# The first unit of the expert stage made of rounded products, with the router's product inside it

### What does this kernel compute?

```python
def _moe_forward(x, Wg, W1, W2, W3):        # x 256 x 128, E = 8 experts, H = 352, TOPK = 2
    logits = xt @ Wg.T
    scores = jax.nn.softmax(logits, axis=-1)
    w, idx = jax.lax.top_k(scores, TOPK)
    w = w / (w.sum(axis=-1, keepdims=True) + 1e-20)
    cw = jnp.zeros((T, E), xt.dtype).at[jnp.arange(T)[:, None], idx].add(w)
    h = jax.nn.silu(jnp.einsum('td,ehd->teh', xt, W1)) * jnp.einsum('td,ehd->teh', xt, W3)
    out = jnp.einsum('teh,edh->ted', h, W2)
    y = jnp.einsum('te,ted->td', cw, out)
...
x = _layernorm(x + _L1_ffn_ref(x, L1_ffn_Wg, L1_ffn_W1, L1_ffn_W2, L1_ffn_W3), axis=-1)
```

### What does the change do?

The first expert's weights are rounded in full, its first 128 lanes too. Out of PSUM each half of x is first copied rounded, as x_high, then as x3T; the remainder x_low comes in two halves. The first unit consists of six products of rounded operands: four that need x_high alone, then the router's product, then the two with x_low. The idle products ahead write bank 3 instead of bank 0.

```diff
--- before.py
+++ after.py
@@ -50,7 +50,7 @@
 
 def rounded(e):
 
-    return slice(e * W13 + (P if e == 0 else 0), (e + 1) * W13)
+    return slice(e * W13, (e + 1) * W13)
 
 
 LN_EPS = 1e-5
@@ -85,7 +85,7 @@
             z_dve z_one z_act r2_p r2 stats2 std2 std3 rstd2 rstd3 xc x2 x2T_p x2T qk_p norms_p slots_p vg_p values
             gates squares lanes_high keys_high lanes_low norms_high norms slots_act slots_dve d_p u u_act dist logd
             w product inverse halves w_pool avT_p avT av_p rden1 o0 o oT_p oT out_p xb1 stats4 std4 rstd4 x3
-            x3T_p x_high x_low x3T logits1_p logits1 chain1 shifted1 exp1 picked1 cw w_high w_high_dve
+            x3T_p x_high_act x_high_dve x_low x3T logits1_p logits1 chain1 shifted1 exp1 picked1 cw w_high w_high_dve
             w_low w_dve gu_p silu h down_p y stats5 std5 rstd5 stored result""".split()
         s = {n: c.enter_context(nc.semaphore("s_" + n)) for n in names}
 
@@ -477,6 +477,7 @@
 
 
             act.wait_ge(s["x3T_p"], 1)
+            nc.scalar.activation(x_high[:, 0:P], x3T_banks[0][:, 0:P], ACT.Copy).then_inc(s["x_high_act"], 1)
             nc.scalar.activation(x3T[:, 0:P], x3T_banks[0][:, 0:P], ACT.Copy).then_inc(s["x3T"], 1)
 
             for u in range(UNITS):
@@ -729,11 +730,13 @@
 
 
             dve.wait_ge(s["x3T_p"], 2)
+            nc.vector.tensor_copy(x_high[:, P:SEQ], x3T_banks[1][:, 0:P]).then_inc(s["x_high_dve"], 1)
             nc.vector.tensor_copy(x3T[:, P:SEQ], x3T_banks[1][:, 0:P]).then_inc(s["x3T"], 1)
+            dve.wait_ge(s["x_high_dve"], 1)
+            nc.vector.tensor_tensor(x_low[:, P:SEQ], x3T_banks[1][:, 0:P], x_high[:, P:SEQ].bitcast(F32), ALU.subtract
+                                    ).then_inc(s["x_low"], 1)
             dve.wait_ge(s["x3T"], TILES)
-            nc.vector.tensor_copy(x_high[:], x3T[:]).then_inc(s["x_high"], 1)
-            dve.wait_ge(s["x_high"], 1)
-            nc.vector.tensor_tensor(x_low[:], x3T[:], x_high[:].bitcast(F32), ALU.subtract).then_inc(s["x_low"], 1)
+            nc.vector.tensor_tensor(x_low[:, 0:P], x3T[:, 0:P], x_high[:, 0:P].bitcast(F32), ALU.subtract).then_inc(s["x_low"], 1)
             r = route[1]
             dve.wait_ge(s["logits1_p"], 1)
             nc.vector.tensor_copy(r["logits"][:].rearrange("p t e -> p (t e)"), logits_bank[:, 0:TILES * E]
@@ -978,11 +981,27 @@
             for t in range(TILES):
                 pe.wait_ge(s["x3"], t + 1)
                 turn(x3T_banks[t], x3, t).then_inc(s["x3T_p"], 1)
-            keep_busy(BUSY[13], 0)
+            def product(u, weights, moving, opens=False):
+
+                n = size_of(u)
+                for i in range(2):
+                    out = gu_banks[u % 4][0:n, i * SEQ:(i + 1) * SEQ]
+                    last = mm(out, weights[:, columns_of(u)[i]], moving[:], start=opens and i == 0, stop=False,
+                              skip_group_check=True)
+                return last
+
+            keep_busy(BUSY[13], 3)
+            pe.wait_ge(s["w_low"], 1)
+            pe.wait_ge(s["x_high_act"], 1)
+            pe.wait_ge(s["x_high_dve"], 1)
+            product(0, gate_high, x_high, opens=True)
+            product(0, gate_low, x_high)
             pe.wait_ge(s["x3T"], TILES)
             for t in range(TILES):
                 last = mm(logits_bank[:, t * E:(t + 1) * E], x3T[:, t * P:(t + 1) * P], w_router[:, 1, :], start=True, stop=True)
             last.then_inc(s["logits1_p"], 1)
+            pe.wait_ge(s["x_low"], TILES)
+            product(0, gate_high, x_low).then_inc(s["gu_p"], 1)
 
             def three(out, weights, moving):
 
@@ -991,11 +1010,9 @@
                 mm(out, w_h, m_l[:], start=False, stop=False)
                 return mm(out, w_l, m_h[:], start=False, stop=True)
 
-            for u in range(UNITS + DOWN):
+            for u in range(1, UNITS + DOWN):
                 if u < UNITS:
                     n = size_of(u)
-                    if u == 1:
-                        pe.wait_ge(s["x_low"], 1)
                     if u % NCH == 0:
                         pe.wait_ge(s["w_low"], u // NCH + 1)
                     if u >= 4:
@@ -1003,10 +1020,7 @@
                     for i in range(2):
                         lanes = columns_of(u)[i]
                         out = gu_banks[u % 4][0:n, i * SEQ:(i + 1) * SEQ]
-                        if u == 0:
-                            last = mm(out, gate_raw[:, lanes], x3T[:], start=True, stop=True)
-                        else:
-                            last = three(out, (gate_high[:, lanes], gate_low[:, lanes]), (x_high, x_low))
+                        last = three(out, (gate_high[:, lanes], gate_low[:, lanes]), (x_high, x_low))
                     last.then_inc(s["gu_p"], 1)
                 if u >= DOWN:
                     v = u - DOWN
```

### What did one profiled run look like?

The page is one execution under the profiler, slowest core; times in us unless marked ns, Lnnn a source line. Parts: engine busy times, 40 slices in busy tenths (PEclk is TensorE's granted clock), DMA queues, the critical chain, the costliest instruction groups (busy, mean ns, idle before and its releaser), DMA issues.

```text
span 95.2 us, 1651 instructions; the slowest of 8 cores (94.7 to 96.0 us)
## 1 busy us (share of the span) xinstructions
PE 82.6 (87%) x594; PEld 70.7 (74%) x594; DVE 65.2 (69%) x197; ACT 57.9 (61%) x91; POOL 27.3 (29%) x30
## 2 busy tenths in 40 slices
PE   3989997999499589969999887999999999999900
PEld 3969896559347378569966446899999999999800
DVE  4333666598795999999999985685636437337570
ACT  0586396769978989899999921723333333333610
POOL 5002500000049999968990000057000000000000
PEclk9999999999999955555599999999999999999999
DMA  1999999999300000000000000000000000000001
GB/s 23 89 286 250 289 359 334 348 321 359 139 5 0 0 0 3 0 7 0 0 0 0 0 0 7 0 0 0 0 0 0 10 0 0 0 0 0 0 0 55
DMA packets 2949, 6.87 MB, mean 72 GB/s; under 512 B 573, under 2 KB 1725, under 8 KB 2814
## 3 DMA queue, kind: packets, MB, share of 16 engines
q1 hardware_dynamic: 2510, 6.24, 21.0%
q10 hardware_dynamic: 432, 0.54, 3.2%
HBM read 6.65 MB, written 0.13 MB: 71 GB/s over the span
## 4 chain that ended last, share of the span: by engine, by line
PE 54%; DVE 28%; ACT 6%; issue 6%; DMA 3%; DVEq 0%; ACTq 0%
PE bank L1022 12%; DVE sb_w L649 8%; PE bank L791 6%; PE bank L990 6%; PE bank L992 6%; PE bank L991 6%; PE bank L848 4%; DVE sb_product L684 3%; DMA sb_x<-x 3%; PE bank L940 2%; PE bank L794 2%; DVE sb_inverse L686 1%; DVE sb_slots L643 1%; ACT L404 1%; DVE sb_stats L496 1%
## 5 line engine op out<-in xcount | busy, mean ns | idle before, releaser
L791 PE MATMUL bank<-sb_idle_high 128*128 128x256 f32 x138 | 24.0, 333 | 2.3 <-DVE sb_idle_high L506 1.6
L791 PEld LDWEIGHTS bank<-sb_idle_high 128*128 128x128 f32 x138 | 21.7, 236 | 3.5 <-DVE sb_idle_high L506 1.6
L487 ACT ACTIVATE sb_silu<-bank 128x256 f32<-128x256 f32 (+1 forms) x24 | 9.2, 383 | 18.7 <-PE bank L992 16.8
L768 DVE TENSOR_TENSOR sb_h<-bank,sb_silu 128x256 f32<-128x256 f32 (+1 forms) x24 | 10.2, 423 | 12.1 <-PE bank L1022 8.7
L333 POOL TENSOR_TENSOR sb_gate_low<-sb_gate_raw,sb_gate_high 128x704 fp32r<-128x704 f32 (+1 forms) x8 | 12.9, 1666 | 16.7 <-DVE sb_gate_high L627 16.7
L990 PE MATMUL bank<-sb_x_high,sb_gate_high 128*128 128x256 f32 (+1 forms) x46 | 14.8, 323 | 0.0
L1022 PE MATMUL bank<-sb_w_down,sb_h 128*128 128x128 f32 (+1 forms) x96 | 14.5, 275 | 0.0
L992 PE MATMUL bank<-sb_x_high,sb_gate_low 128*128 128x256 f32 (+1 forms) x46 | 12.9, 280 | 0.0
L991 PE MATMUL bank<-sb_x_low,sb_gate_high 128*128 128x256 f32 (+1 forms) x46 | 12.9, 280 | 0.0
L1022 PEld LDWEIGHTS bank<-sb_w_down,sb_h 128*128 128x128 f32 (+1 forms) x96 | 12.6, 190 | 0.2 <-DVE sb_h L768 0.2
L438 ACT ACTIVATE sb_w<-sb_w 128x1024 f32<-128x1024 f32 x8 | 8.1, 1055 | 0.8 <-DVE sb_w L649 0.5
(11 more groups left out here) (196 smaller groups left out, 134.9 us busy)
## 6 DMA issues: line engine op xcount, KB each, us to landing
sb_gate_raw<-w_gate_up SPq DMA_DIRECT2D x4, 704.0 KB, 10.9
sb_w_down<-w_down SPq DMA_DIRECT2D x1, 1536.0 KB, 18.2
sb_w_exp<-w_exp SPq DMA_DIRECT2D x1, 512.0 KB, 9.2
sb_rows<-rows ACTq DMA_DIRECT2D x1, 264.0 KB, 7.0
sb_sel_norms_raw<-sel_norms SPq DMA_DIRECT2D x1, 260.0 KB
sb_w_qkvg<-w_qkvg ACTq DMA_DIRECT2D x1, 256.0 KB, 5.7
sb_sel_lanes_raw<-sel_lanes SPq DMA_DIRECT2D x1, 256.0 KB, 7.7
sb_x<-x SPq DMA_DIRECT2D x1, 128.0 KB, 3.1
```

Of the source, the lines that this page charges most:

```text
L487: nc.scalar.activation(silu[u % RING][0:n, :], gu_banks[u % 4][0:n, 0:SEQ], ACT.Silu).then_inc(s["silu"], 1)
L768: nc.vector.tensor_tensor(h[u % RING][0:n, :], gu_banks[u % 4][0:n, SEQ:2 * SEQ], silu[u % RING][0:n, :], ALU.mult).then_inc(s["h"], 1)
L791: mm(bank[at][:, 0:SEQ], idle_high[:, 0:P], idle_high[:], start=True, stop=True)
```

### What were the times without the change?

| | us |
|---|---|
| median of 3 runs | 103.53 (98.08 to 103.59) |
| profiled execution, its own time | 98.0 |
| its span on the eight cores | 94.7 to 96.0 |

### What was expected?

The prediction took TensorE to set the pace where the change acts. Its terms summed as -0.27 + 0.25 = about 0, so likeliest 98.0 us, the profiled execution's level, with a range of 97.4 to 103.7 us.

### Faster or slower?

New time over old: 1.036, so slower.

| | before | after |
|---|---|---|
| median, us | 98.61 (6 runs) | 101.56 (6 runs) |
| ratio, undisturbed runs | | 1.036, 95% interval 1.029 to 1.043 |
| profiled execution, its own time | 98.0 | 102.31 |
| its span on the eight cores | 94.7 to 96.0 | 96.3 to 100.6 |

The change made the kernel slower by 3.6%, about 3.5 us. In many executions, those of the kernel before too, some cores are granted a clock near 0.81 and the time is near 103 us whatever the kernel; the two medians hold such executions, while the ratio and all that follows leave them out.

A forecast was written before the change was run, and what follows sets the result against it.

The forecast's parts named there:

- strongest way to slower: Head of the expert stage: router and choice of experts another 0.2 to 0.3 us later, giving 98.3 us, still within 2%.
- 0.3 us more on GpSimd: Wider rounding: some 0.3 us of added GpSimd work, fitting where it sat idle 0.83 us behind ScalarE.
- a gain of 0.27 us: Head of the expert stage, TensorE: six products of rounded operands make the first unit 0.27 us shorter, 0.70 instead of 0.97.
- a wait of 0.25: First down product, TensorE: ready by 65.10 us, it waits for the first h until about 65.35, since the router ends later.
- The router's 0.52 us: Head of the expert stage, TensorE: the router's product takes 0.52 us, running from 62.96 to 63.48 us in the new order.
- The 0.11 us on ScalarE: Wider rounding: 0.11 us more work on ScalarE, going into 0.40 us of idle time.
- GpSimd's power for the router: Behind the router: GpSimd's power comes 0.46 us later, about 67.17 us, still meeting VectorE's use near 67.3.

### Why was the prediction wrong?

It forecast 98.0 us, no change, and gave "slower" a chance of 0.03; the kernel became slower, 101.6 us. Its range of 97.4 to 103.7 us holds that time by luck, since no term of it stood for this loss, and its strongest way to slower (98.3 us) lay at the head of the expert stage, 20 us behind the place of the loss.

**The main cause.** The wider rounding makes GpSimd's remainders end 0.3 us later (they took 13.18 us instead of 12.89), and through that VectorE loses a race for SBUF to GpSimd, 20 us ahead of the expert stage. In the distance weights VectorE adds epsilon on 128x1024 while GpSimd finishes its remainders, and the addition ends 0.55 us behind them, 0.3 us later than before (1.20 us long instead of 0.91). VectorE's product of 128x512 then comes 0.04 us behind GpSimd's own addition instead of 0.24 ahead of it, and takes 2.40 us instead of 0.69 on seven of eight cores. The reciprocals, the later halves and the third group's products of TensorE wait in line behind it. With the wider rounding alone, the head of the expert stage as before, a core with the long product and full clock ended 1.95 us later; with the rest of the change kept and only that remainder moved behind the contested instructions, the product took 0.69 us on every core and the kernel 98.59 us, against 98.73 for the kernel before (a second run took 100.01 us, for a reason that isn't known). With the order of the two instructions forced, 1.8 to 2.0 us came back on undisturbed cores though GpSimd started later.

The Trainium skill states this mechanism on its page "SBUF — State Buffer", section "SBUF: two separate sides": VectorE's second pair of ports is GpSimd's only one, and for a VectorE instruction with two inputs in SBUF, against one of GpSimd that reads SBUF, it is "an exclusive lock, not a bandwidth split", held for the whole instruction of whichever starts first. VectorE's product and GpSimd's addition are such a pair, and the traces agree: one of the two is always the long one. Where VectorE started 0.09 us or more ahead, it kept its 0.69 us, and where GpSimd started 0.02 us or more ahead, it kept its 1.89 us and the product took 2.38 to 2.42; with GpSimd 0.01 us ahead by the records, GpSimd's took 2.45 us once, and VectorE's 2.42 to 2.43 three times.

**The step that failed.** The prediction read the rows behind the roundings as idle time: 0.3 us more on GpSimd fit into 0.83 us of waiting for ScalarE, so it was called free. It was free for GpSimd, whose next instruction started 1.19 us after the start of VectorE's addition, as before. It was not free for VectorE, which was held by those same remainders. The sign was already in the rows of before: VectorE's addition took 0.91 us on seven cores (0.91 to 0.95), where GpSimd's remainders still ran, and 0.69 on core 0, where GpSimd had been idle 1.11 us; and GpSimd's addition took 2.20 us on core 3 and 1.97 on core 0. Durations that differed between cores for the same shape were waits here, though the profile counts them as busy.

**The clock.** The long product left TensorE a gap of 1.58 us, instead of 0.40, ahead of the products with the third group of distance weights. On one core of the profiled execution the granted clock fell to half (1.2 of 2.4 GHz) in that gap, for some 6.5 us, and 16 products took 1.94 us instead of 1.07; that core ended 59.5 us after VectorE's addition, the others 57.4, which makes 2.1 us, and the slowest core is the time. Four cores fell in all, one here and three with the wider rounding alone. All four had the long product and had come back early from the half clock of the stretch before (0.71 to 0.75 granted in 44 to 46 us); nine cores with the same product that came back later (0.50) did not fall, nor did twelve that came back early in kernels or runs with the product at 0.69 us. By these counts the gap is needed, but is not enough. With idle products in the gap no core fell, and the time was 100.4 to 100.7 us instead of 100.9 to 102.3, but on another chip and with no core with the long product back early; that the idle products prevent the fall is not shown. For the slowest core of the profiled execution the sum is 0.2 (a later start) + 2.0 (product) + 0.3 (head) + 2.1 (clock) = 4.6 us, as its span shows (96.0 to 100.6). Of the 3.5 us between the undisturbed runs, the share of the clock is what is left of 2.0 and 0.3, about 1.2 us; that split is an estimate, not measured.

**The head of the expert stage.** The forecast there was a gain of 0.27 us turned into a wait of 0.25, so nothing. The mechanism was right: the later router put off the choice of experts, the first h came right behind the mask, and TensorE stood idle until it was there. Two sizes were off. The unit gained 0.09 us, not 0.27: its first four products took 0.71 us, the router's 0.34 and the last two 0.34, not 0.46, 0.52 and 0.23. The router's 0.52 us had been read where it stood first behind the idle products; whoever stands first there seems to pay some 0.2 us, which is read from the two traces and not tested. That alone would not have mattered, as h sets the start. And the wait had a price that the sum left out: TensorE finished, stood idle 0.11 us, and the four down products took 0.68 us instead of 0.44 when started from rest. The profile puts the 0.11 us down as issue; that it is the wait for h is read from the end of h, 0.11 us before the load of those products' weights. Together the head costs 0.25 to 0.33 us: +0.25 with the remainder moved away, 57.38 - 57.05 = 0.33 between the full change and the rounding alone.

**What held.** The 0.11 us on ScalarE was absorbed (its idle time behind the rounding shrank from 0.40 to 0.30 us), and GpSimd's power for the router was in time; nothing behind the first down products shows a new wait.

### What carries over to other kernels?

Idle time behind an instruction of GpSimd is slack for GpSimd alone; before it is spent, look at what VectorE does in it, for the two took turns in SBUF here, and a shift of 0.3 us reversed who went first. Where two instructions of these engines start within some 0.3 us of one another and one is long, fix their order by a wait, the critical one first, or move the uncritical work away; here 0.91 us of GpSimd's work cost nothing once it stood behind the contested stretch. And a wait taken in the place of work of the same length isn't neutral on TensorE: behind a wait of 0.11 us four products took 0.24 us more.

### What did the runs show of the hardware that was not expected?

- Who goes first sets who pays, and the records don't resolve it at 0.01 us: with GpSimd's start that much ahead, VectorE's product took 0.69 us on one core and 2.42 to 2.43 on three. The prices are unequal: 0.55 us for GpSimd when it comes second, 1.7 us for VectorE. So one program splits into two kinds of core in the same execution: with the wider rounding alone six cores of eight lost the turn.
- Equal gaps do not have equal effect on TensorE's clock: 0.42 us busy of 2.00 on two cores, and only one fell to half, at a cost of 2.1 us. They differed earlier: the one that fell had come back from half clock before 46 us (0.71 granted in 44 to 46 us), the other behind 46 us (0.50).
